# Graph convolution on one core: the indirect stores of a unit wait for a filter layer one unit further on

## The diff under test

GpSimd issues the stores of unit n when the count of finished second filter layers has reached n+4, so after that of unit n+3; before, it was n+3, after that of unit n+2. The last unit to which this applies moves by one, and the ones behind it wait for all of the layers, as before. The ring keeps its four slots.

```diff
@@ -589,8 +589,8 @@
                 wait_for(pool, s_idx, n, 1, 1)
                 wait_for(pool, s_key, n, 1, 1)
                 wait_for(pool, s_msg, n, 1, 1)
-                if n.i is not None or FREE <= n.base <= n_units - 3:
-                    wait_for(pool, s_w, n, 1, 3)
+                if n.i is not None or FREE <= n.base <= n_units - 4:
+                    wait_for(pool, s_w, n, 1, 4)
                 elif n.base >= FREE:
                     pool.wait_ge(s_w, n_units)
                 pool.sem_inc(s_go, 1)
```

## The program it belongs to

```python
h = jnp.maximum(_layernorm(x, axis=-1), 0.0)
# the layer, with f_ij = edge_attr_20, rcut_ij = edge_weight, idx_i = src, idx_j = dst
h = h @ W_in2f.T
Wij = smu(f_ij @ W_f1.T + b_f1) @ W_f2.T + b_f2
Wij = Wij * rcut_ij[:, None]
x_ij = h[idx_j] * Wij
agg = jax.ops.segment_sum(x_ij, idx_i, num_segments=h.shape[0])
out = smu(agg @ W_o1.T + b_o1) @ W_o2.T + b_o2
return x + out
```

## Where the time went without the edit

| | us |
|---|---|
| time, median of 3 runs | 5154.31 (5149.72 to 5154.71) |
| the profiled execution: its own time, its span | 5159.26, 5157.5 |
| TensorE busy | 3882.1 (75% of the span) |
| VectorE busy | 3842.0 (74%) |
| GpSimd busy | 3055.2 (59%) |
| ScalarE busy | 2180.4 (42%) |

### One profiled run, no edit

One profiled execution on the slowest core, in us unless ns is written; L12 is line 12 of the kernel. 1 busy time (PEld: TensorE's weight loads), 2 busy tenths in 40 slices (PEclk: granted clock), 3 DMA queues, 4 the chain that ended last, 5 costly groups with the idle time before them and its releaser, 6 DMA issues.

```text
span 5157.5 us, 90216 instructions
## 1 busy us (share of the span) xinstructions
PE 3882.1 (75%) x19070; PEld 2525.6 (49%) x19070; DVE 3842.0 (74%) x13416; ACT 2180.4 (42%) x7302; POOL 3055.2 (59%) x3173
## 2 busy tenths in 40 slices
PE   5666667777777777777777778887777888888788
PEld 2333334444444444444444455555455555555557
DVE  7777667777777777777777777777777777778887
ACT  4566444444443444443444344344444433344443
POOL 4665666565666566566666555656566555556663
PEclk8888888898988988888898888899898988899989
DMA  6455445555544444444444444454445555455557
GB/s 177 130 148 148 132 125 147 148 148 149 148 139 124 131 127 126 132 129 125 129 129 127 134 144 146 146 156 137 132 136 142 152 150 146 147 163 161 153 145 209
DMA packets 467312, 736.89 MB, mean 143 GB/s; under 512 B 87264, under 2 KB 265802, under 8 KB 466880
## 3 DMA queue, kind: packets, MB, share of 16 engines
q1 hardware_dynamic: 299382, 461.45, 34.7%
q0 software_dynamic: 100000, 206.60, 11.8%
q10 hardware_dynamic: 67626, 65.48, 3.8%
HBM read 465.36 MB, written 267.82 MB: 142 GB/s over the span
## 4 chain that ended last, share of the span: by engine, by line
another core or an unknown queue 29%; PE 27%; DVE 17%; issue 13%; ACT 11%; ACTq 2%; DMA 1%; POOL 0%; DVEq 0%; SPq 0%; POOLq 0%
PE p_w L1228 6%; PE p_m L1234 6%; PE p_h L1243 5%; PE p_z L1223 5%; ACT msg L733 4%; PE p_seg L1273 4%; DVE hg L1012 4%; DVE product L1020 3%; ACT hg L727 3%; DVE seg_hot L1046 2%; DVE act L989 2%; DVE onehot L998 2%; DVE pick L993 1%; ACT gelu L717 1%
## 5 line engine op out<-in xcount | busy, mean ns | idle before, releaser
L598 POOL DMA_INDIRECT sorted_rows<-msg,row_idx x3125 | 3014.2, 965 | 2024.7 <-issue 951.4
L733 ACT ACTIVATE msg<-p_m,weight 128x128 f32<-128x128 f32 x3136 | 896.3, 369 | 1829.2 <-remote 1244.2
L1234 PE MATMUL p_m<-ident,hg 128*128 128x128 f32 x3136 | 582.8, 316 | 1085.9 <-DVE hg L1012 904.6
L1020 DVE CUSTOM_DVE_ANT_0 product<-onehot,p_pos,start_at 128x112 bf16<-128x112 bf16 x3136 | 852.5, 327 | 691.9 <-remote 658.3
L1273 PEld LDWEIGHTS p_seg<-seg_hot,seg 128*128 128x128 f32 x8288 | 1054.8, 195 | 417.6 <-issue 412.6
L1273 PE MATMUL p_seg<-seg_hot,seg 128*128 128x112 f32 x8288 | 1057.7, 276 | 75.6 <-issue 56.5
L1234 PEld LDWEIGHTS p_m<-ident,hg 128*128 128x128 f32 x3136 | 394.8, 159 | 1301.7 <-DVE hg L1012 797.9
L1228 PE MATMUL p_w<-act,w_f 128*128 128x512 f32 x1568 | 953.9, 694 | 5.9 <-DVE act L989 4.4
L1223 PE MATMUL p_z<-attr,w_f 128*128 128x512 f32 x1568 | 881.2, 646 | 63.2 <-DMA attr<-in_attrT 24.7
L1012 DVE SCALAR_TENSOR_TENSOR hg<-p_w,bias_w,hg 128x512 f32<-128x512 f32 x784 | 587.3, 749 | 321.0 <-ACT hg L727 132.6
L1243 PE MATMUL p_h<-pick,win 128*128 128x512 bf16 x2352 | 773.8, 445 | 0.6 <-DMA win<-h 0.6
(11 more groups left out here) (116 smaller groups left out, 2116.0 us busy)
## 6 DMA issues: line engine op xcount, KB each, us to landing
seg<-sorted_rows SPq DMA_DIRECT2D x448, 322.5 KB
seg<-sorted_rows SPq DMA_DIRECT2D x196, 516.0 KB
ends<-ends SPq DMA_DIRECT2D x392, 256.0 KB
sorted_rows<-msg,row_idx POOLq DMA_INDIRECT x3125
sorted_rows<-zero_rows ACTq DMA_DIRECT2D x336, 129.0 KB
win<-h SPq DMA_DIRECT2D x392, 96.0 KB
attr<-in_attrT SPq DMA_DIRECT2D x392, 80.0 KB
seg<-sorted_rows SPq DMA_DIRECT2D x56, 387.0 KB
```

The source lines that it names most:

```text
L598: pool.indirect_dma_start(out=sorted_rows[:, :], out_offset=bass.IndirectOffsetOnAxis(ap=row_idx[:, slot, k:k + 1], axis=0), in_=msg[:, sl ...
L733: last = act.activation(msg[:, slot, k, 0:F], p_m[:, k, :], ACT.Copy, scale=weight[:, bass.ds(n.value(TILES_U, k), 1)])
L1020: last = dve.tensor_tensor_reduce(out=product[:, k, :], in0=onehot[:, slot, k, :], in1=p_pos[:, 0:BUCKETS], scale=1.0, scalar=start_at[:, ...
L1234: last = pe.transpose(p_m[:, k, :], hg[:, v, k, :], ident[:, :])
```

## On the chip

Run time went up by 6.5%.

The changed kernel is slower: 5498.92 us (median of 9 runs, 5473.09 to 5541.09) beside 5161.58 us (10 runs, 5149.72 to 5173.96), a ratio of 1.0651 (95% interval 1.0621 to 1.0680), or +337 us, 0.43 us for each of the 784 units. The ratio leaves out the longest run, 5541.09 us, as a slow one.

A forecast was written before the change was run, and what follows sets the result against it. The prediction took GpSimd's store issue, about 5.06 us of 6.6 us a unit, as a limit but not the only one. To 5154 us it added some 90 us of waiting for the ring: 5245 us, range 5070 to 5600.

The forecast's parts named there:

- no work is added: At GpSimd's indirect stores: the change removes no work; each filter layer still releases one group, only that of a unit earlier.
- the shift of the stores by itself costs nothing: GpSimd's starts stay where they are at first; what moves is when the messages land, one unit later.
- the row numbers on VectorE would be the wait for the ring that counts: On VectorE, row numbers of unit n need the stores of unit n-4 landed; in the sample 1.9 us late.
- The size of one wait and how often it comes: VectorE ahead of the row numbers: 1.9 us, with 1.6 us estimated for landing, in half the units; uncovered 745 us.
- The share that other waits swallow: Most of the 745 us vanishes where the next unit waits anyway; about an eighth is real, some 90 us.
- The strongest way to the other side: VectorE held back makes ScalarE's 7 us waits rarer; a tenth of 1244 us less gives 5030 us; chance faster 0.28.

## Review

### Why the prediction had the direction and missed the size

The main cause of the 337 us: the stores of a unit now land one unit later, and the four slots for the row numbers no longer cover that. VectorE, in line with the product that TensorE needs next, waits 1056.9 us for them. With eight slots for the row numbers and nothing else enlarged but the loop body, the changed kernel took 5198.72 us beside 5205.76 us of the kernel before on the same chip (ratio 0.9985); with four slots and the same loop body it took 5440.34 us.

- **That no work is added, and that the shift of the stores by itself costs nothing: right.** With eight slots for messages and row numbers the kernel took 5202.91 us with the new wait and 5202.11 us with the old one. VectorE and GpSimd are as busy as before (3839.8 and 3044.8 us).
- **That the row numbers on VectorE would be the wait for the ring that counts: right.** ScalarE's keys, which the prediction left out, waited for the ring too, 625.6 us. That cost nothing: with eight slots for the row numbers and four for the messages, ScalarE still waited 491.8 us for the stores and the time was that of the kernel before.
- **The size of one wait and how often it comes: under.** The prediction took 1.9 us in half of the units, 745 us. Measured were 1056.9 us over 417 waits, 2.5 us each, and 1204.5 us of idle time ahead of the row numbers in all. That about half of the units would wait was right, though no row stood behind it. The 1.9 us held 1.6 us for landing, which was too little: in the changed kernel the 417 waits ended 2.78 us (median) after the last issue of the group they needed, 1.33 us at the least. The 1.6 us was also read from the wrong place, the end of a long wait of ScalarE ahead of the weighting, which wasn't a wait for a landing (below).
- **The share that other waits swallow: over. This is the step that failed.** The prediction let an eighth of the new wait reach the end; it was a quarter. In the two traces VectorE waited 1155.9 us more ahead of the row numbers; 549 us of waiting ahead of the places, 251 us ahead of the product and 57 us elsewhere went away, and 299 us were left. A quarter of 1156 us instead of an eighth of 745 us is 289 instead of some 90 us: the share was out by a factor of two, the wait by one of 1.55. The eighth had been worked out from nothing: the sample showed a delay that would be swallowed in one unit, not how many units are like it.
- **The strongest way to the other side: its mechanism came, its sum did not.** The prediction saw the long waits of unknown release get rarer when VectorE is held back. They did: ahead of the weighting they fell from 1244.2 to 519.4 us. But they gave way to the wait that held VectorE back, and were no saving on top of it.

The range, 5070 to 5600 us, held the measured time, but it was wide, and the prediction's own time for the other side, 5030 us, lay outside it. The forecast of 5245 us had the sign and about a quarter of the 337 us.

What releases the long waits of the kernel before isn't shown by any run here, but a slot of the ring doesn't. By the program the weighting waits for TensorE's transposes of its unit and for the unit's slot, and the keys ahead of it wait for the same slot. In the stretch that the prediction read, the keys were written, and the transposes recorded, well before the weighting started at 4043.88 (timelines of ScalarE and of TensorE before the change):

```profile
4036.62 0.20 ACT L721 ACTIVATE msg<-node_p 128x4 f32<-128x4 bf16 x1
...
4037.84 0.66 PE L1234 MATMUL p_m<-ident,hg 128*128 128x128 f32 x4
```

So the slot was free 7 us before the wait ended, and that it ended 1.6 us after two groups of stores in a row had been issued says nothing of a landing. With eight slots, where neither row numbers nor keys wait for stores, these waits stayed, 1346.2 us with the new wait of the stores and 1320.1 us with the old one. That leaves the transposes; what held their result back for 5.4 us after the recorded end isn't shown.

### What to carry to other kernels

A signal that starts a transfer later also takes a step from the ring that the transfer empties: count the steps from start to landing against the slots before moving it, and enlarge the slots of what the busiest chain writes, here 16 bytes a partition and slot, before those of the large buffer. A wait that is added where another, unexplained one already stands is swallowed in part; take the part from how many units have such a wait, not from one sample. Read landing times from waits that are certainly for a landing, and from many of them: here they went from 1.33 to 11.18 us.

### What was not expected of the hardware

The landing of a group of four indirect stores, read in the changed kernel from 417 waits for it, took 1.33 to 11.18 us from the end of the last issue, with a median of 2.78 us. It was no shorter after a pause in the issue (2.99 us, against 2.68 us with the next group right behind), but it went with the load on the DMA engines: 1.70 us in the quarter of the waits with the least busy engines, 3.25 us in the quarter with the busiest. The Trainium skill, "DMA: Bandwidth & Descriptors", section "Anatomy of one DMA — SWDGE (gpsimd) path", gives a fixed cost of about 2.0 us for one such transfer, most of it the confirmation that the last byte was written. The 1.70 us lie near it and the 3.25 us well above, and for this kernel the measurement decides.
